# Another order of TensorE's work inside a sampling tile that also carries scan units

## What was changed

In a tile TensorE now does: the projection of the tile before, the spread of B, the `middle` part of the preparing work, the spread of C for the next unit, the gather of this unit, the section's step, the transposes, and then the second unit in the same way. The convolution, the first of each two offset products, the turn of the offsets and the first of each two turns of x go to the middle; the rest stays at the end of the tile. Before, the gather of a tile's last unit and the spread of C behind it stood in the next tile. The steps of a section are spread over later units, each consumer one unit behind its producer. The output's normalisation is moved behind its last product, so the average and the product are one step of TensorE.

```diff
# TensorE
             def tile(T):
-                own = units(T)
-                before = units(T - 1)
+                own, later = units(T), prepared_in(T)
                 if T:
                     project(T - 1)
-                if before:
-                    after_c(before[-1])
                 if own:
                     after_scan(own[0])
-                if own[1:]:
+                if later:
+                    middle(*later)
+                if own:
                     after_c(own[0])
                 turn(T)
                 if own[1:]:
                     after_scan(own[1])
+                    after_c(own[1])

             def after_scan(V):
                 if V + 1 < NUNIT:
                     spread_b(V + 1)
-                chain(V)

             def after_c(V):
-                gather_y(V)
                 if V + 1 < NUNIT:
                     spread_c(V + 1)
+                gather_y(V)
+                chain(V)

-            def prepare(q, h, s):
+            def middle(q, h, s):
                 if 1 <= s <= 7:
                     conv(q, h, s - 1)
-                if s == 8:
-                    pair(order(q, 1 + h), slot_at(q, 1 + h, s))
                 if 11 <= s <= 14:
                     offset(q, h, 2 * (s - 11))
-                    if s < 14:
-                        offset(q, h, 2 * (s - 11) + 1)
                 if 15 <= s <= 16:
                     turn_offsets(q, h, s - 15)
                 if 17 <= s <= 18:
                     turn_x(q, h, 2 * (s - 17))
+
+            def prepare(q, h, s):
+                if s == 8:
+                    pair(order(q, 1 + h), slot_at(q, 1 + h, s))
+                if 11 <= s < 14:
+                    offset(q, h, 2 * (s - 11) + 1)
+                if 17 <= s <= 18:
                     turn_x(q, h, 2 * (s - 17) + 1)

             def out_last(X):
                 own = image_rows(X)
-                pe.wait_ge(l_xn, START + X + 1)
-                pe.matmul(ps_f[own, :], wpg[own, own], t0[own, :], start=True, stop=True).then_inc(l_last, 1)
+                other = upper if own.start == 0 else lower
+                pe.wait_ge(l_outk, START + X + 1)
+                pe.matmul(ps_f[own, :], wpg[own, own], t0[own, :], start=True, stop=True)
+                pe.matmul(ps_f[other, :], ave[own, own], t1[own, :], start=True, stop=True).then_inc(l_avep, 1)
...
# TensorE, chain: the number n of the unit at which a step is done
project_u 0 -> two products at 0, two at 1; project_gate 1 -> 3; step_sizes 2 -> 5; b_and_c 3 -> 7
out 7 -> 10; out_average 8, out_last 10 -> out_last 13; centre 7 -> 10; average 8 -> 13
# ScalarE: take_u 0 -> 2; silu 1 -> 4; soft 2 -> 6; high 3 -> 8; mid 5 -> 10
#          out_take 7 -> 12; out_root 8 -> 14; keep 7 -> 12; root_in 8 -> 14
# VectorE: step 3 -> 7; left 4 -> 9; low 6 -> 11; out_scale 9, finish 11 -> finish 15; scale_in 9 -> 15
#          prepare: grow one tile earlier (s 1 to 7), place one tile earlier (s 15 and 16)
```

More of the change, by code:

```diff
@@ L836, in stage_flow @@
                                        "closed"))
-        l_outp, l_outk, l_avep, l_outl, l_outr, l_xn, l_last, l_final = (
-            s_.sem("l_" + x) for x in ("outp", "outk", "avep", "outl", "outr", "xn", "last", "final"))
+        l_outp, l_outk, l_avep, l_outl, l_outr, l_xn,  l_final = (
+            s_.sem("l_" + x) for x in ("outp", "outk", "avep", "outl", "outr", "xn", "final"))
         l_in = [s_.sem(f"l_in{i}") for i in range(3)]
@@ L843, in stage_flow, with program @@
         NLOAD = 15
-        def program(add_up, prepare, tile, normal, set_up, intro):
+        def program(add_up, prepare, tile, normal, set_up, intro, middle=lambda q, h, s: None):
             for s in range(4):
@@ L849, in program @@
             for s in range(NF):
+                middle(0, 0, s)
                 prepare(0, 0, s)
@@ L881, in slot_at, with prepared_in @@
             return NSEQ * (b // 2) + NF * (b % 2) + s if b >= 0 else -1
+        def prepared_in(T):
+            q, r = divmod(T, NSEQ)
+            b, s = 2 * q + r // NF, r % NF
+            return ((b + 1) // 2, (b + 1) % 2, s) if r < 2 * NF and b + 1 < NB else None
         def units(T):
@@ L1134, in prepare @@
                     pad(q, 0, h)
-                if 2 <= s <= 8:
-                    grow(q, h, s - 2)
+                if 1 <= s <= 7:
+                    grow(q, h, s - 1)
                 if s == 8:
@@ L1143, in prepare @@
                     pad(q, 1, h)
+                if s == 15:
+                    place(b, 0)
                 if s == 16:
-                    place(b, 0)
-                if s == 17:
                     place(b, 1)
@@ L1274, in close, with finish @@
                 dve.tensor_tensor(lyg[g][:], lgate[g][:], ps_y, ALU.mult).then_inc(l_closed, 1)
-            def out_scale(X):
+            def finish(X):
                 own = image_rows(X)
                 dve.wait_ge(l_outr, START + X + 1)
[L1279 to L1283, removed]
+                dve.tensor_tensor(t0[own, :], ps_f[own, :], t2[own, :], ALU.mult).then_inc(l_xn, 1)
+                dve.wait_ge(l_xn, START + X + 1)
                 v = lx[X % 3][own, :]
-                dve.scalar_tensor_tensor(v, ps_f[own, :], b_last[own], v, ALU.add, ALU.add).then_inc(l_final, 1)
+                dve.scalar_tensor_tensor(v, t0[own, :], b_last[own], v, ALU.add, ALU.add).then_inc(l_final, 1)
             def times_b(V):
@@ L1315, in chain @@
                 if S + 1 < NSECT:
-                    if n == 3:
+                    if n == 7:
                         step(S + 1)
-                    if n == 4:
+                    if n == 9:
                         left(S + 1)
-                    if n == 6:
+                    if n == 11:
                         low(S + 1)
[L1322 to L1327, removed]
+                if br == 0 and X and n == 15:
+                    finish(X - 1)
+                if br == 1 and X + 2 < NCK and n == 15:
                     scale_in(X + 2)
@@ L1352, in _ @@
             close(NSECT - 1)
-            out_scale(NCK - 1)
             finish(NCK - 1)
@@ L1515, in average, with project_u @@
                 pe.matmul(ps_f, ave[:], t0[:], start=True, stop=True).then_inc(l_averaged, 1)
-            def project_u(F):
+            def project_u(F, taps):
                 X, own = F // 2, slice(F % 2 * CH, (F % 2 + 1) * CH)
[L1519 to L1529, removed]
+                if taps[0] == 0:
+                    if F % 2 == 0:
+                        pe.wait_ge(l_affine, START + X + 1)
+                    if F == 0:
+                        pe.wait_ge(l_logged, START + 2)
+                    else:
+                        pe.wait_ge(l_left, START + F)
+                    if F >= 4 and F % 2 == 0:
+                        pe.wait_ge(l_final, START + F // 2 - 1)
+                    if F >= 3 and F % 2 == 1:
+                        pe.wait_ge(l_logged, START + min((F + 3) // 2, NCK))
+                for j in taps:
                     ins = pe.matmul(ps_f, wt4[own, j, :], l12[X % 3][own, j:j + LC], start=(j == 0), stop=(j == 3))
-                ins.then_inc(l_conved, 1)
+                if taps[-1] == 3:
+                    ins.then_inc(l_conved, 1)
             def project_gate(F):
@@ L1590, in chain @@
                     if n == 0:
-                        project_u(S + 1)
+                        project_u(S + 1, (0, 1))
                     if n == 1:
+                        project_u(S + 1, (2, 3))
+                    if n == 3:
                         project_gate(S + 1)
-                    if n == 2:
+                    if n == 5:
                         step_sizes(S + 1)
-                    if n == 3:
+                    if n == 7:
                         b_and_c(S + 1)
                 if br == 0 and X:
-                    if n == 7:
+                    if n == 10:
                         out(X - 1)
-                    if n == 8:
-                        out_average(X - 1)
-                    if n == 10:
+                    if n == 13:
                         out_last(X - 1)
                 if br == 1 and X + 2 < NCK:
-                    if n == 7:
+                    if n == 10:
                         centre(X + 2)
-                    if n == 8:
+                    if n == 13:
                         average(X + 2)
@@ L1616, in intro @@
                 if i == 6:
-                    project_u(0)
+                    project_u(0, range(4))
                 if i == 7:
@@ L1651, in tile @@
                     after_scan(own[1])
+                    after_c(own[1])
             pe.wait_ge(consts, START + 16 * (NLOAD + 1))
-            program(add_up, prepare, tile, normal, set_up, intro)
+            program(add_up, prepare, tile, normal, set_up, intro, middle)
             project(NTILE - 1)
-            if units(NTILE - 1):
-                after_c(units(NTILE - 1)[-1])
             out(NCK - 1)
-            out_average(NCK - 1)
```

(28 more changed lines are left out.)

## The computation

```python
x = x + L0(gn(x))                      # 7x7 neighbourhood mix
x = x + L1(gn(x), weight, bias)        # 3x3 convolution
# L2: offsets and a mask by 3x3 convolutions, four corners gathered for each of 9 taps,
#     weighted, then a product with reg_w
sampled = v00*(1-wy)*(1-wx) + v01*(1-wy)*wx + v10*wy*(1-wx) + v11*wy*wx
x = x + einsum('bkhwc,ock->bohw', sampled * mask, w2)
# L3: for two orderings of the channels
def step(h, inp):
    dt_t, B_t, C_t, u_t = inp
    h = exp(dt_t * A) * h + (dt_t * u_t) * B_t
    return h, einsum('bdn,bn->bd', h, C_t)
# then y * silu(z) @ W_out, a sum of both, a layer norm over channels, and W_p, b_p
x = x + L3(gn(x), ...)
```

## Baseline

| what | value |
|---|---|
| median of 3 runs | 6297.99 us |
| the profiled execution | 6302.32 us, its span 6300.5 us |
| granted TensorE clock, mean | 0.814 of full speed |
| TensorE matmul busy | 4721.9 us (75%) |
| VectorE busy | 4967.0 us (79%) |
| ScalarE busy | 2610.0 us (41%) |
| GpSimd busy | 4670.0 us (74%) |
| gathers, L1002, 1764 of them | 1805.0 us busy, 1023 ns each |

### Its profile

How to read it: one execution, slowest core, us unless ns; L and a number is a source line. 1 busy time by engine, 2 the same in 40 slices (tenths; PEclk the granted TensorE clock), 3 DMA queues, 4 the chain that set the end, 5 groups by cost and what they waited for, 6 DMA issues and landing times. The chain is left out here.

```text
span 6300.5 us, 56610 instructions
## 1 busy us (share of the span) xinstructions
PE 4721.9 (75%) x15116; PEld 2456.9 (39%) x15116; DVE 4967.0 (79%) x4643; ACT 2610.0 (41%) x4324; POOL 4670.0 (74%) x3300
## 2 busy tenths in 40 slices
PE   3777546565777777777776468888888888888887
PEld 2656523332333433333343224444444444444443
DVE  5889626776576766767677559999999999999998
ACT  2222111111322223232222157667666676666765
POOL 1777617777575666657567459999999999999997
PEclk8788766556666676767766589999999999999999
DMA  6666623435232333224233335444454444444443
GB/s 166 135 133 134 133 74 104 123 104 157 77 106 75 105 112 92 87 74 121 75 107 100 88 109 170 152 157 160 151 169 147 165 159 150 164 155 156 159 151 120
DMA packets 370244, 799.89 MB, mean 127 GB/s; under 512 B 195728, under 2 KB 238832, under 8 KB 365620
## 3 DMA queue, kind: packets, MB, share of 16 engines
q1 hardware_dynamic: 284116, 563.11, 29.9%
q0 software_dynamic: 84672, 231.32, 12.1%
q10 hardware_dynamic: 1120, 1.61, 0.1%
HBM read 717.22 MB, written 56.07 MB: 123 GB/s over the span
## 5 line engine op out<-in xcount | busy, mean ns | idle before, releaser
L1002 POOL DMA_INDIRECT fl_quad<-table,fl_idx x1764 | 1805.0, 1023 | 1023.6 <-issue 496.0
L2742 POOL TENSOR_TENSOR ma_hc<-ma_h,ma_cc 128x784 f32<-128x784 f32 x896 | 1647.9, 1850 | 205.4 <-DVE ma_h L2643 177.6
L2287 PE MATMUL ma_bank<-ma_hc,ident 128*128 128x392 f32 x3584 | 1335.0, 494 | 9.4 <-POOL ma_hc L2742 7.0
L2643 DVE TENSOR_TENSOR_SCAN ma_h<-ma_da,ma_state,ma_bank 128x784 f32<-128x784 f32 x672 | 1241.0, 1847 | 87.0
L2512 ACT ACTIVATE ma_da<-ma_dt,ma_a_neg 128x784 f32<-128x784 f32 x896 | 829.8, 943 | 240.6 <-DVE ma_h L2643 158.7
L2630 DVE TENSOR_TENSOR ma_bank<-ma_dtu,ma_bank 128x784 f32<-128x784 f32 x896 | 860.5, 960 | 75.9 <-PE ma_bank L2274 75.0
L2287 PEld LDWEIGHTS ma_bank<-ma_hc,ident 128*128 128x128 f32 x3584 | 616.4, 189 | 393.3 <-POOL ma_hc L2742 32.3
L1480 PE MATMUL fl_bank<-ident,fl_tap 128*128 128x128 f32 (+1 forms) x980 | 228.9, 391 | 638.3 <-DVE fl_xres L1188 585.7
L2274 PE MATMUL ma_bank<-ma_bc,ma_sel 96*128 96x512 bf16 (+1 forms) x1792 | 450.5, 333 | 329.6 <-DVE ma_h L2643 314.5
L1164 DVE TENSOR_TENSOR fl_part<-fl_quad,fl_bank 128x2304 f32<-128x2304 f32 x196 | 497.0, 2536 | 200.3 <-DMA fl_quad<-table,fl_idx 194.5
L1309 DVE TENSOR_TENSOR fl_lhc<-fl_lh,fl_bank 128x448 f32<-128x448 f32 x224 | 138.9, 620 | 476.8 <-PE fl_bank L1577 474.8
(11 more groups left out here) (314 smaller groups left out, 7772.1 us busy)
## 6 DMA issues: line engine op xcount, KB each, us to landing
ma_cc<-c_rows SPq DMA_DIRECT2D x448, 784.0 KB, 4.2
mx_win<-flat SPq DMA_DIRECT2D x64, 878.0 KB, 10.4
fl_quad<-table,fl_idx POOLq DMA_INDIRECT x1764, 2.7
table<-fl_xt SPq DMA_DIRECT2D x64, 392.0 KB
mx_mask<-in_c_mask SPq DMA_DIRECT2D x56, 294.0 KB, 4.5
ma_xs<-ma_x SPq DMA_DIRECT2D x56, 196.8 KB, 5.4
ma_xs<-ma_x SPq DMA_DIRECT2D x56, 196.5 KB, 6.0
mx_xf<-flat SPq DMA_DIRECT2D x8, 816.0 KB, 15.8
```

Of the source, the lines that this page charges most:

```text
L1002: gp.indirect_dma_start(quad[i][:, kk, :], None, table, bass.IndirectOffsetOnAxis(ap=idx[i][:, kk:kk + 1], axis=0))\
L2287: ins = pe.matmul(ps_y[:, t, :], ident[:], hc[:, n % RH, at], start=False, stop=(n == DS - 1))
L2643: dve.tensor_tensor_scan(h[:, i % RH, :], da[:, i % RH, :], ps_bu[i % 2], before, ALU.mult, ALU.add).then_inc(scand, 1)
L2742: gp.tensor_tensor(hc[:, i % RH, :], h[:, i % RH, :], cc[:, i % (NGRP * GRP), :], ALU.mult)\
```

## Timing with the edit

Faster: a run takes 5.0% less time than it did.

The kernel after takes 5982.48 us (median of 4 runs, 5977.68 to 5987.16), against 6299.76 us before in the same comparison: a ratio of 0.9496, 95% interval 0.948 to 0.9513, or 317 us less.

The account below looks back on a forecast made before the run. The prediction took a VectorE-TensorE loop to bound the scan stretch, with GpSimd's gathers as floor. Of about 480 us open to removal, the floor left about 310; half, about 155 us, was expected, giving 6145 us, range 6020 to 6260.

Parts of the forecast that it names:

- the loop of VectorE and TensorE: From first to last scan, a hand-to-hand loop of these engines holds the kernel; VectorE's largest wait is for C's spread.
- About 480 us of wait for C: Over the scan stretch, VectorE's wait for the spread of C, about 480 us, is open to removal; not all comes back.
- The wait for the spread of B: In the scan tiles, this VectorE wait, which cost 49.5 us, will inherit some of the removed wait for C.
- half of that floor's room, about 155 us: In the scan stretch, the expected gain: half the room GpSimd's gathers leave, about 155 us or 1.15 us a tile.
- The room: GpSimd's gathers set a floor; its wait for indices, about 310 us over the scan stretch, is what can be gained.
- Where the change acts: Only where sampling tiles carry scan units, 1631.5 to 3540.4 us: some 1,910 us, about 134 tiles, 14.2 us each.
- The strongest way to the other side: Convolution mid-tile delays transposes and B's spread, VectorE waits what it saved, sections' tail lengthens: about 6330 us; slower 0.06.
- The slower answers of the section steps: Part of the slower case: the sections' slower answers lengthen their tail; no separate size, about 6330 us for the whole case.

## Review

### Why the prediction was right on the cause and wrong on the size

**The main cause.** In the sampling tiles that also carry scan units, TensorE's list put a tile's preparing work (convolution, offsets, turns), the projection and the gather of the last product in front of the spread of C that VectorE needed next. VectorE stood 474.8 us for it between the first scan and the last. The change moved the spread ahead and the preparing work into the time in which TensorE had stood before the transposes. The wait is 3.3 us now, and the stretch takes 1597.9 us for 1908.9. How much of that came through TensorE's granted clock, which rose from 0.68 to 0.76 with it, no run separates. The two moves are both needed, and overlap: with the preparing work alone moved to the middle the kernel took 6091.46 us, with the spread of C alone ahead, and in its own unit's tile, 6082.27, with both 5982.87, against 5982.48 for the whole change and 6301.22 for the kernel before.

**What bounds the stretch: right.** The prediction named the loop of VectorE and TensorE. With one of a tile's nine gathers left out, the kernel before kept its stretch at 1901.9 us for 1908.9, so no more than some 7 us there hung on GpSimd.

**What is removed, and where some returns: right.** About 480 us of wait for C were called open to removal, and 471.5 (474.8 - 3.3) went. The wait for the spread of B was said to inherit some: it rose from 54.3 to 103.3 us. What had not been seen is that the two moves guard against each other's rest: the spread of C alone ahead pushed the wait for B to 227.7 us, and the preparing work alone in the middle left 283.5 us of wait for C.

**How much comes back: wrong.** The step that failed is "half of that floor's room, about 155 us". The room was well judged, at 310 us, from GpSimd's wait for indices. But the stretch took 311.0 us of it, all there was: GpSimd's wait for indices fell from 313.2 to 10.8 us, and its work with the gaps between gathers, 1580.7 us, now fills 99% of the stretch. Nothing in the profile spoke for one half. VectorE had 1343.7 us of work in the stretch and TensorE 1413.7, and both lie below GpSimd's 1578 us, so no other engine's work stood in the way of the full room. With one gather of nine left out of the kernel after, the stretch fell by 62.7 us more, though the gathers' time fell by 162.4: the gathers did set the pace, and the loop of VectorE and TensorE lies close below it. The range ended at 6020 us, though 6298 less the prediction's own 310 is 5988: the floor that it had worked out was left out of its own range.

**Where the change acts: too narrow.** Only tiles with scan units were counted. The preparing work also moved in the tiles ahead of them. From the first scaling to that of tile 59, the first with scan units, it took 704.8 us before and 691.3 after (927.7 to 1632.5, 920.9 to 1612.2), 13.5 us less. With the preparing work alone in the middle it was 690.4 us, and with the spread of C alone 703.9, so this part belongs to the middle. The first scaling itself came 6.8 us sooner, for which no run gives a cause, and what follows the last scan took 6.8 us longer.

**The strongest way to the other side: did not come.** It was that the work in the middle delays the transposes and the spread of B by what was saved. TensorE's wait ahead of the transposes more than halved (350.9 to 146.1 us), and the tiles with a convolution, 15.06 us before, take 11.24. Single tiles with offsets do show the delay (4.73 us for B in one of them), and these are the ones that stayed longest, 13.17 us.

**The slower answers of the section steps** were feared as a cost. They are neither cost nor gain here: with the old steps and the two moves the time is 5982.87 us, and in both kernels the gathers fill 99% of the stretch, so a small cost or gain elsewhere would not show. Where the preparing work stays at the tile's end, the steps together with the fused output bring 26 us (6056.26 against 6082.27).

### What to carry to other kernels

When two engines hand work back and forth in program order, look for the small instruction that the other engine needs next and for what stands ahead of it. Put it first, and put the long independent work where its engine waits anyway; test the two apart, since either alone may merely move the wait to the next handover. Then add up the next engine's busy time and gaps over the stretch: if no third engine's work comes close, forecast that this floor is reached, and let the range hold it. Stretches of the same loop that lack the suspected work (here the tiles with no image to prepare, 11.62 us against 15 to 18) show how far the loop comes down without it. They do not show which engine will hold it there: with one of nine gathers left out these tiles took 11.49 us before the change, where the loop held them, and 10.19 after it, where the gathers do.

### What the runs showed of the hardware

- TensorE's granted clock rose with the change, from 0.68 to 0.76 in the scan stretch, and the same instructions took 1196.3 us of TensorE's time for 1413.7. The kernels with one part of the change lie between: 0.71 with the preparing work alone in the middle, 0.73 with the spread of C alone; with both and the old section steps it was 0.75. In one tile with offsets (2824.71 to 2835.72 us of the kernel after) the clock was 1.00, the upper level (2.4 GHz), after TensorE had run from 2809.92 us on without a gap that its timeline shows; in the same tile of the kernel before (3129.37 to 3152.39 us) it was 0.58, mostly at the lower level (1.2 GHz), with TensorE stopped for 2.65 us ahead of the transposes in the tile before. Of the 311.0 us by which the stretch is shorter, TensorE's busy time gave 217.4 and its idle time the rest (495.2 to 401.6 us). So a part of the gain may have come through the clock, as fewer waits let TensorE run faster and that shortened the waits again. No run here separates that part. The Trainium skill, page "TensorE: Matmul & The Clock Gate", section "What's actually happening", says that "the default state is throttled, and activity releases the throttle"; by that rule, the trace agrees in direction (0.68 to 0.76 as TensorE's idle time shrank).
- A gather that begins while VectorE adds the two halves of the weighted corners takes longer than the others. In the scan stretch of the kernel after, 137 gathers begin during this addition and take 1.53 us in the median; 112 were already running when it began and take 0.95. GpSimd's timeline of the kernel after (start, duration, line, idle before):

```profile
2809.06 0.95 POOL L1009 DMA_INDIRECT fl_quad<-table,fl_idx  x1 [0.30 <-issue]
...
2815.31 0.94 POOL L1009 DMA_INDIRECT fl_quad<-table,fl_idx  x1 [0.30 <-issue]
2816.55 2.12 POOL L1009 DMA_INDIRECT fl_quad<-table,fl_idx  x1 [0.30 <-issue]
2818.98 0.95 POOL L1009 DMA_INDIRECT fl_quad<-table,fl_idx  x1 [0.31 <-issue]
```

  The gather of 2.12 us begins at the start of the addition that VectorE ran from 2816.50 us for 1.35 us; the one at 2809.06 us begins during the scaling (2808.07 us, for 2.56 us), which reads one input from PSUM, and takes 0.95. Since the gathers now set the pace, this lengthens the tile: nine gathers of 0.95 us with their gaps of 0.30 come to 11.25 us, and the tiles with no image to prepare take 11.66. The Trainium skill, page "SBUF — State Buffer", section "SBUF: two separate sides", describes a pair of ports that VectorE and GpSimd lock against each other, also for a VectorE instruction with two SBUF inputs where GpSimd's reads SBUF. The times agree with that, as the gather that comes second is the one that takes longer; no run here took the addition away, so it is not shown as the cause.
